# A decoder layer on eight cores: first products in plain fp32, freely placed score and second products, the gate power on GpSimd, and a new order of all items

### Which function is being tuned?

```python
def layer(x, ctx):                      # x, ctx: (64, 128, 256) fp32, 64 sequences
    # 1: causal self-attention, 16 heads of 64, position bias from R = X @ Wr + br (10 per head)
    Q, K, V, R = X @ Wq + bq, X @ Wk, X @ Wv, X @ Wr + br
    D[n, t, p] = b_nd[n, t - p] if t >= p else 0
    logits = Q @ K.T / sqrt(64) + causal(0, -1e9) + einsum("bhtn,ntp->bhtp", R, D)
    x = layernorm(x + (softmax(logits) @ V) @ Wproj + bproj)
    # 2: causal cross-attention to ctx, 16 heads of 16
    x = layernorm(x + xattn(x, ctx, ctx))
    # 3: mixture of 8 experts (256 -> 128 -> 256), the 2 best of each token
    vals, idx = top_k(x @ w_gate.T, 2); gates = scatter(softmax(vals), idx)
    h = gelu(einsum("th,eih->tei", x, w_fc))
    x = layernorm(x + einsum("tei,ehi,te->th", h, w_proj, gates))
```

### Which lines change?

R/0, R/1, Q/0 and K/0 of group 0 are taken as plain fp32 matmuls of the staged weights and the raw tokens, ahead of any split; the refill of those stages, and of the raw tokens, waits for them. Loads are issued in another order, the second token tile and the wv halves at places of the table. The score pair and the second-product pair of a step stand in the table as SCORE and WEIGH. The power of the gate moves from ScalarE's Exp to GpSimd's `pow`. The Toeplitz table's rounding moves partly to ScalarE, and its sign into the subtraction of `C`. The order of all items is new. The diff, cut to its core:

```diff
@@ STEPS @@
-    -7: ("SPLIT/0@0 XS@0", "", "CONST@0 SPLIT/1@0 SPLIT/2@0 RS/0@0 SPLIT/3@0"),
-    -6: ("SPLIT/4@0", "", "R/0@0"),
-    -5: ("R/1@0", "C/0@0", "C/1@0 XS@1"),
-    -4: ("K/0@0", "", "SPLIT/5@0"),
-    -3: ("", "K/1@0", "RS/1@0"),
-    -2: ("C/2@0 SPLIT/6@0 Q/0@0", "", "R/2@0 C/3@0"),
-    -1: ("V/0@0 RS/2@0", "", "R/3@0 C/4@0 Q/1@0 RS/3@0"),
-    0: ("", "", "R/0@1 C/5@0 K/2@0 RS/0@1"),
...
-    66: ("WO/1@3 WOT/1@3", "X2L/0@3 MO/3@2 ST@2 RT/0@3", "LN2/1@3 GA/0@3 GATE/0@3 GX/0@3 FC/0@3 MON@2 X2L/1@3"),
-    67: ("", "MOT@2 X2T/1@3", "FC/1@3 FC/2@3 GT/0@3 GX/1@3 RT/1@3 GB/0@3 FC/3@3 GA/1@3 GATE/1@3 LN3@2 GB/1@3 FC/4@3"),
+    -7: ("XS@0 RS/0@0 R/0@0 SPLIT/0@0 SPLIT/1@0 CONST/0@0 LW/5@0 CONST/1@0 SPLIT/2@0 R/1@0", "", ""),
+    -6: ("Q/0@0 RS/1@0 C/0@0", "RS/2@0 LW/6@0", ""),
+    -5: ("R/2@0", "SPLIT/3@0", ""),
+    -4: ("C/1@0", "C/2@0 SPLIT/4@0", "Q/1@0 R/3@0"),
+    -3: ("K/0@0", "LX@0 C/3@0", "SPLIT/5@0 K/1@0"),
+    -2: ("", "C/4@0", "SPLIT/6@0"),
+    -1: ("", "SCORE Q/2@0 K/2@0", ""),
+    0: ("V/0@0", "XS@1 RS/3@0 C/5@0", "Q/3@0"),
+    1: ("SCORE C/6@0 R/0@1", "R/1@1 RS/0@1", ""),
+    2: ("V/1@0 C/7@0 K/3@0 WEIGH", "", "LDX@0"),
+    3: ("SCORE SPLIT/7@0 SPLIT/8@0 C/0@1", "C/1@1 V/2@0", ""),
...
+    66: ("X2L/0@3 MO/2@2 RT/0@3", "", "MO/3@2 WOT/1@3 GA/0@3"),
+    67: ("FC/0@3 FC/1@3", "MON@2 X2T/1@3 LN2/1@3", "GX/1@3 GATE/0@3 GT/0@3 FC/2@3 X2L/1@3 RT/1@3 GB/0@3 GB/1@3"),
     68: (
+        "HG/0@3 FC/3@3 GB/2@3 FC/4@3",
+        "FC/5@3 GA/1@3 GATE/1@3 HG/1@3 GT/1@3 HG/2@3 MO/0@3 GB/3@3 MOT@2 GB/4@3 FC/6@3 GB/5@3 HG/3@3",
+        "HG/4@3 MO/1@3 FC/7@3 GB/6@3 MO/2@3 HG/5@3 MO/3@3 LN3@2 HG/6@3 MON/0@3 MO/4@3 GB/7@3 HG/7@3 ST@2 "
+        "ST/0@3 MOT/0@3 MO/5@3 MON/1@3 MO/6@3 MOT/1@3 LN3/0@3 ST/1@3 LN3/1@3 MO/7@3",
...
+DIRECT = (("R", 0, 0), ("R", 1, 0), ("Q", 0, 0), ("K", 0, 0))
...
+                if n == EARLY - 2:
+                    sp.wait_ge(pe["R"], 2)
+                elif n == EARLY - 1:
+                    sp.wait_ge(pe["Q"], 1)
                 sp.dma_start(stage(n), split_w[n][0]).then_inc(ld_w[stage_of(n)], 16)
...
+                if g == 1 and what == "XS":
+                    sp.wait_ge(pe["R"], 2)
+                    sp.wait_ge(pe["K"], 1)
...
+            load_raw(raw_users[0])
             load_w(0)
-            load_raw(raw_users[0])
             sp.dma_start(br_s[0:R3, :], br[:, :]).then_inc(ld_br, 16)
+            sp.dma_start(const[:, :], consts[:, :]).then_inc(ld_const, 16)
             sp.dma_start(c_s[0][0:R3, :], b_diag[:, :]).then_inc(ld_toep, 16)
-            sp.dma_start(const[:, :], consts[:, :]).then_inc(ld_const, 16)
+            load_w(1)
+            load_w(2)
             sp.dma_start(bq_s[:, :], bq[:, :]).then_inc(ld_bq, 16)
-            for n in range(1, 5):
-                load_w(n)
+            load_w(3)
+            load_w(4)
             sp.wait_ge(const_pool, 1)
             sp.dma_start(scratch[:, :].rearrange("k (t w) -> t k w", w=ROW)[:, :, 4 * T:ROW],
-                         c_s[1][:, 0:T].unsqueeze(1).to_broadcast([P, 8, T])).then_inc(pad_w, 16)
-            load_raw(raw_users[1])
...
-                    elif what == "SPLIT" and (EARLY - 4 <= n < EARLY - 2 or EARLY <= n < NW - 2):
+                    elif what == "SPLIT" and EARLY <= n < NW - 2:
                         load_w(n + 2)
+                    elif what == "LW":
+                        load_w(n)
+                    elif what == "LX":
+                        load_raw(raw_users[1])
...
+            def direct(it):
+                what, n, g = it
+                F = free_bank(it)
+                te.wait_ge(ld_xt, 16)
+                for k in range(KC):
+                    if what == "R" or k == 0 or what == "K":
+                        te.wait_ge(ld_w[0 if what == "R" else k + (1 if what == "Q" else 3)], 16)
+                    elif what == "Q":
+                        te.wait_ge(ld_w[2], 16)
+                    if what == "R":
+                        last = nc.tensor.matmul(F[0:R3, 0:N2], stage(0)[:, k, n * R3:(n + 1) * R3],
+                                                cols(raw, k, N2), start=k == 0, stop=k == KC - 1)
+                if what != "R":
+                    for j in range(2):
+                        c = 2 * n + j
+                        for k in range(KC):
+                            last = nc.tensor.matmul(F[:, j * N2:(j + 1) * N2],
+                                                    stage((1 if what == "Q" else 3) + k)[:, c * P:(c + 1) * P],
+                                                    cols(raw, k, N2), start=k == 0, stop=k == KC - 1)
+                last.then_inc(pe[what], 1)
...
+                if it in DIRECT:
+                    direct(it)
+                    return
+                if g == 0 and n == sum(d[0] == what for d in DIRECT) and what in first_use:
                     wait_split(te, first_use[what])
...
+            def place(it, t):
+                if it[0] == "SCORE":
+                    score_pair(t + 1)
+                elif it[0] == "WEIGH":
+                    weigh_pair(t - 2)
+                else:
+                    item(it)
             for t in range(FIRST, END):
                 first, second, third = table.get(t, ([], [], []))
-                for it in first:
-                    item(it)
-                if t % 2:
-                    score_pair(t + 1)
-                else:
-                    weigh_pair(t - 2)
-                for it in second:
-                    item(it)
+                for it in first + second:
+                    place(it, t)
                 turn(t)
                 for it in third:
-                    item(it)
+                    place(it, t)
...
+                elif what == "CONST" and n == 0:
+                    act.wait_ge(ld_toep, 16)
+                    nc.scalar.activation(toep[0:R3, :], c_s[0][0:R3, :], ACT.Copy).then_inc(const_act, 1)
+                    act.wait_ge(ld_const, 16)
+                    act.wait_ge(const_act, 1)
+                    nc.scalar.activation(y[0:R3, :], toep[0:R3, :].bitcast(F32), ACT.Copy,
+                                         scale=pick[0:R3, 4:5]).then_inc(const_act, 1)
                 elif what == "Q":
...
+                    if g == 0 and n == 0:
+                        wait_split(act, 3)
...
-                elif what == "GX":
-                    a, b = seqs(it)[0], seqs(it)[-1] + 1
-                    act.wait_ge(tops_ready, g + n + 1)
-                    nc.scalar.activation(gsc[:, 2 + a:2 + b], gsc[:, a:b], ACT.Exp).then_inc(gexp_ready, 1)
...
                     nc.vector.tensor_tensor(c_s[n % 2][:, :].rearrange("p (h t) -> p h t", h=4),
-                                            F[:, :].rearrange("p (h t) -> p h t", h=4),
-                                            cmask[:, :].unsqueeze(1).to_broadcast([P, 4, T]), ALU.add).then_inc(ev["C"], 1)
+                                            cmask[:, :].unsqueeze(1).to_broadcast([P, 4, T]),
+                                            F[:, :].rearrange("p (h t) -> p h t", h=4), ALU.subtract).then_inc(ev["C"], 1)
...
+            nc.gpsimd.memset(euler[:, :], EULER).then_inc(euler_set, 1)
...
+                elif what == "GX":
+                    a, b = seqs(it)[0], seqs(it)[-1] + 1
+                    pool.wait_ge(tops_ready, g + n + 1)
+                    nc.gpsimd.tensor_tensor(gsc[:, 2 + a:2 + b], euler[:, a:b], gsc[:, a:b], ALU.pow).then_inc(gexp_ready, 1)
```

More of the change, by code:

```diff
@@ L26 @@
 HALF = 8
+EULER = 2.718281828459045
 BY_SEQUENCE = ("WO", "WON", "WOT", "LN2", "X2T", "X2L", "RT", "GX", "GA", "GATE", "GT", "FC", "GB", "HG", "MO",
@@ L62 @@
[L62 to L124, removed]
-    66: ("WO/1@3 WOT/1@3", "X2L/0@3 MO/3@2 ST@2 RT/0@3", "LN2/1@3 GA/0@3 GATE/0@3 GX/0@3 FC/0@3 MON@2 X2L/1@3"),
-    67: ("", "MOT@2 X2T/1@3", "FC/1@3 FC/2@3 GT/0@3 GX/1@3 RT/1@3 GB/0@3 FC/3@3 GA/1@3 GATE/1@3 LN3@2 GB/1@3 FC/4@3"),
[19 rows of a table added]
+    12: ("", "WEIGH", ""),
@@ new lines @@
+    13: ("R/0@2 SCORE X1L@0", "", ""),
+    14: ("", "QX@0 WEIGH RS/0@2", ""),
+    15: ("V/3@1 SCORE", "", "R/1@2 C/0@2"),
+    16: ("VX@0", "RS/1@2 WEIGH", ""),
+    17: ("LDX@1 SCORE", "WP/0@1", ""),
+    18: ("WPN@1 WP/1@1 WPT@1", "C/1@2 LN1@1 WEIGH", ""),
+    19: ("R/2@2 C/2@2 SCORE X1T@1", "X1L@1 K/0@2", ""),
+    20: ("RS/2@2 Q/0@2", "C/3@2 WEIGH", ""),
+    21: ("C/4@2 SCORE", "R/3@2", "C/5@2 Q/1@2"),
+    22: ("WEIGH", "", ""),
+    23: ("CS@1 SCORE", "V/0@2", ""),
+    24: ("Q/2@2 WEIGH RS/3@2", "", "WON@0 K/1@2"),
@@ new lines @@
+    25: ("WO@0 WOT@0", "LN2@0 SCORE QX@1", "C/6@2 X2L@0 X2T@0"),
+    26: ("K/2@2 LDX@2 GX@0 RT@0", "WEIGH", "Q/3@2"),
+    27: ("K/3@2", "C/7@2 XS@3 SCORE GA@0 V/1@2", ""),
+    28: ("V/2@2 V/3@2 WEIGH GATE@0", "", "R/0@3"),
+    29: ("", "RS/0@3 SCORE R/1@3", ""),
+    30: ("KX@1 WEIGH", "", ""),
+    31: ("Q/0@3 C/0@3 C/1@3", "SCORE", ""),
+    32: ("", "GT@0 VX@1 WEIGH", "WP/0@2"),
+    33: ("", "SCORE", "WP/1@2"),
```

(110 more changed lines are left out.)

3 lines of the change are left out of this document (1 added, 2 removed), and 12 rows, old and new, of the table STEPS.

### What did one profiled run look like?

How to read it: one execution, slowest core, us unless ns; L and a number is a source line. 1 busy time by engine, 2 the same in 40 slices (tenths; PEclk the granted TensorE clock), 3 DMA queues, 4 the chain that set the end, 5 groups by cost and what they waited for, 6 DMA issues and landing times.

```text
span 368.7 us, 8510 instructions; the slowest of 8 cores (359.9 to 368.7 us)
## 1 busy us (share of the span) xinstructions
PE 326.9 (89%) x2864; PEld 296.5 (80%) x2864; DVE 239.9 (65%) x981; ACT 213.9 (58%) x703; POOL 119.9 (33%) x130
## 2 busy tenths in 40 slices
PE   0277689999899999999899999999988898999994
PEld 0266679898897879889789999988877887888994
DVE  1576586776756597576678754857466768866444
ACT  2345276674667277566736984666469547954400
POOL 2043222431335133432422533522333643262022
PEclk9999989999999999999999999999999999998579
DMA  7967765556310124231011132140000000000000
GB/s 178 262 197 190 229 204 167 161 169 186 93 59 1 59 87 146 86 116 59 1 60 57 62 113 59 58 144 2 0 3 0 2 3 3 28 2 1 30 0 28
DMA packets 20055, 30.45 MB, mean 83 GB/s; under 512 B 2230, under 2 KB 9910, under 8 KB 20014
## 3 DMA queue, kind: packets, MB, share of 16 engines
q1 hardware_dynamic: 20014, 29.93, 26.9%
HBM read 19.96 MB, written 9.96 MB: 81 GB/s over the span
## 4 chain that ended last, share of the span: by engine, by line
PE 63%; issue 8%; ACT 8%; DVE 7%; DMA 5%; POOL 5%; SPq 3%; POOLq 0%; DVEq 0%
PE ps_f L544 10%; PE ps_f L545 9%; PE ps_f L546 9%; PE ps_t L747 7%; PE ps_s L732 7%; PE ps_mo L589 6%; ACT prob L871 4%; PE ps_av L770 3%; POOL prob L1285 3%; DMA vx<-in_wk 3%; PE ps_mo L575 3%; DMA bias<-bias_scratch 2%; PE ps_av L776 2%; PE ps_f L630 2%; PE ps_s L575 2%
## 5 line engine op out<-in xcount | busy, mean ns | idle before, releaser
L871 ACT ACTIVATE prob<-prob,low 128x128 f32<-128x128 f32 x256 | 99.9, 392 | 66.6 <-DVE low L1185 66.4
L1285 POOL TENSOR_TENSOR prob<-prob,inv 128x512 f32<-128x512 f32 x64 | 67.3, 1052 | 161.6 <-DVE inv L1194 161.4
L1205 DVE COPY prob_t<-ps_t 128x512 f32<-128x512 f32 x64 | 43.9, 686 | 26.4 <-PE ps_t L747 26.2
L871 ACT ACTIVATION_READ_ACCUMULATOR prob<-prob,low 128x1 f32 x256 | 47.9, 187 | 0.0
L747 PE MATMUL ps_t<-const,prob 128*128 128x128 f32 x256 | 40.6, 281 | 5.2 <-POOL prob L1285 4.7
L1185 DVE CUSTOM_DVE_ANT_0 prob<-ps_s,bias 128x128 f32<-128x128 f32 x128 | 29.5, 286 | 15.4 <-PE ps_s L732 10.3
L747 PEld LDWEIGHTS ps_t<-const,prob 128*128 128x128 f32 x256 | 28.0, 140 | 13.0 <-POOL prob L1285 9.5
L1185 DVE CUSTOM_DVE_ANT_0 prob<-ps_s,const 128x128 f32<-128x128 f32 x128 | 29.3, 284 | 4.5 <-PE ps_s L732 4.3
L589 PE MATMUL ps_mo<-wp_s,at 128*128 128x256 f32 x128 | 29.4, 382 | 0.0
L630 PE MATMUL ps_f<-toep,r_st 120*128 120x256 f32 x64 | 14.5, 323 | 13.6 <-DVE r_st L990 9.7
L589 PEld LDWEIGHTS ps_mo<-wp_s,at 128*128 128x128 f32 x128 | 23.7, 190 | 3.4
(11 more groups left out here) (183 smaller groups left out, 932.7 us busy)
## 6 DMA issues: line engine op xcount, KB each, us to landing
bias_scratch<-c_s SPq DMA_DIRECT2D x32, 256.0 KB, 2.1
bias<-bias_scratch SPq DMA_DIRECT2D x32, 256.0 KB, 3.5
raw<-in_x_t SPq DMA_DIRECT2D x4, 256.0 KB, 4.7
at<-in_wv SPq DMA_DIRECT2D x2, 512.0 KB, 8.0
raw<-in_ctx_t SPq DMA_DIRECT2D x4, 256.0 KB, 3.4
wp_s<-in_wproj SPq DMA_DIRECT2D x1, 1024.0 KB, 9.3
x<-in_wfc_t SPq DMA_DIRECT2D x4, 256.0 KB, 4.4
xn<-in_x SPq DMA_DIRECT2D x4, 256.0 KB, 3.4
```

Of the source, the lines that this page charges most:

```text
L871: nc.scalar.activation(p[:, h * T:(h + 1) * T], p[:, h * T:(h + 1) * T], ACT.Exp, bias=low[k % 2][:, h:h + 1], scale=-1.0, accum_out=total ...
L1205: nc.vector.tensor_copy(prob_t[k % 2][:, :], TP[:, :]).then_inc(prob_out[kind], 1)
L1285: nc.gpsimd.tensor_tensor(p, p, inv[k % 2][:, :].unsqueeze(2).to_broadcast([P, 4, T]), ALU.mult).then_inc(normed[kind], 1)
```

### How fast was the old version?

| | |
|---|---|
| device time, 3 runs | 368.72, 373.77, 386.15 us |
| the profiled execution | 370.52 us, span 368.7 us |
| TensorE busy | 326.9 us, 89% of the span |
| VectorE, ScalarE, GpSimd busy | 239.9, 213.9, 119.9 us |
| spans of the cores | 359.9 to 368.7 us |

### Faster or slower?

Faster: a run takes 5.2% less time than it did.

The changed kernel takes 352.1 us (median of 4 runs, 351.65 to 352.51). Against the kernel before, run beside it, the ratio is 0.948 [0.937, 0.960]. In the later jobs of the experiments the kernel before took 368.45 to 369.23 us, against which 352.1 us is a ratio of 0.954 to 0.956, at the upper end of that interval. The profiled executions took 370.52 us before and 352.43 us after, with spans of 368.7 and 350.6 us: 18.1 us less. On the page TensorE is busy 322.0 us (92% of the span) instead of 326.9 us (89%).

The account below looks back on a forecast made before the run. The prediction took TensorE to bound the kernel once attention runs, leaving gains only at the two ends: 370.5 us, minus 4 for the opening, minus 3 for the tail, makes 363.5 us, range 356 to 371.

Parts of the forecast that it names:

- The opening: Up to the first score: R evicted right away, Q/0 and K/0 without splits; 5 us won, taken as 4 us net.
- fp32 products: Opening: 0.5 us each against about 0.35 us for three split ones; twelve add about 2 us, partly in idle time.
- The new order can't shorten TensorE's work from 80 to 320 us: Middle of the kernel: TensorE is nearly always busy at the full clock there, so gains lie only at the two ends.
- The tail: After 332 us: fewer waits in front of TensorE, which bounds there at half clock; taken as 3 us won.
- the case that the clock stays up: Tail: if the idle stretch closes too and the clock stays up, as much as 8 us won.
- nearly idle from 335 to 337.4 us: Tail: TensorE was said to stand nearly idle then, before running at half clock, busy 9.86 of 10 us.
- The gate power: Tail: on GpSimd it removes four table loads of 1.28 us each from ScalarE; fewer waits give 1 to 2 us.

Follow-up runs that it names:

- joined kernels: The changed kernel with the new order only up to step 3 or step 18 and the old order after it: 371.1 us and 364.7 us.

### Why was the prediction right in its direction and far too small?

The forecast was 363.5 us, with a range of 356 to 371; measured were 352.1 us, below the range, at a ratio of 0.948 [0.937, 0.960]. The main cause of the outcome is the new order of the items together with the two edits that it needs, the plain fp32 products at the start and the gate power on GpSimd near the end. It gains 9.0 us up to tile 19 of the 64 softmax tiles: TensorE idles 15.2 us instead of 24.7 ahead of tile 3, and uses that time for work that stood behind it. And it gains 9.4 us from tile 47 on, most of it because TensorE keeps its clock: with the old order put back in the last steps alone (from step 63) the kernel took 363.5 us, with a granted clock of 0.56 instead of 1.00 from 330 to 340 us.

- **The opening: right as far as it was followed.** Its step was that R is evicted at once and Q/0 and K/0 need no split weight, so that the first score comes 5 us earlier, 4 us net of dearer fp32 products. The first score product starts at 26.68 instead of 31.71 us, the first mask, behind the split of a weight on VectorE, 3.2 us earlier (29.92 instead of 33.09 us), and tile 3 4.7 us earlier. K/0 was expected near 18 us and starts at 22.88 us, behind other products. With the four first products as split products again the kernel took 357.7 us, so the plain fp32 products are worth 5.5 us; without them tile 3 comes no earlier than in the kernel before. What was missed is that the opening's gain doesn't stand by itself. With the new opening and the old order from step 4 on, TensorE idled 6.8 us from tile 3 to 19 instead of 1.5, the lead of 4 us at tile 3 was gone at tile 47, and the kernel took 371.1 us.
- **"The new order can't shorten TensorE's work from 80 to 320 us": the step that failed first.** It put everything between the two ends at nothing. From tile 3 to tile 19 (57 to 134 us before) the new order gained 4.3 us, from tile 47 to tile 63 another 2.7 us. The work is not the same there: from tile 3 to 19 TensorE has 646 matmul records instead of 662 and is busy 71.2 us instead of 73.9, since more is done ahead of tile 3, and it idles 1.5 us instead of 3.1. From tile 47 to 63 it has 578 records instead of 596, as 19 more stand behind tile 63, and idles 3.7 us instead of 5.4. Of the gain behind the opening the order up to step 18 does most: the kernel with the new order up to there took 364.7 us, against 371.1 us with it up to step 3 and 361.5 us up to step 46. These differences are more than the gain itself. The joined kernels also lose time that neither the kernel before nor the changed one does: from tile 19 to 47 124.0 and 124.1 us, against 122.5 and 122.8 us.
- **The tail: the right mechanism, taken at the wrong chance.** The forecast named 8 us for the case that the clock stays up and took 3. It stayed up, and from tile 63 to the end the kernel gained 6.7 us (39.9 to 33.2), with 19 more matmul records in it. The clock is nearly all of that: core 1 of the kernel before, which kept a granted clock of 1.00, took 33.5 us for the same stretch, against 39.9 us on core 7. The half-clock stretch of core 7, products 0.21 us apart instead of 0.11, was 17 us long. The forecast also took TensorE to be nearly idle from 335 to 337.4 us before; the trace shows only 0.43 us of idle time there, among router products of 8 and 16 columns and expert products of 128.
- **The gate power: the term that was mis-sized most.** It was given 1 to 2 us, since TensorE and not ScalarE bounded the tail. With the exponential on ScalarE again the changed kernel took 366.0 us, 14 us more. The four table loads are 5.1 us of ScalarE's time, 1.28 us each. The Trainium skill, "ScalarE: Activation LUTs", section "What ACT_TABLE_LOAD costs", states about 1283 ns for one, and the trace agrees. They opened an idle stretch of 2.89 us on TensorE, and behind it the clock halved. That most of the loss is the clock is shown by 24 products that nobody reads, put into that stretch: 355.4 us, with the granted clock back at 1.00 from 340 to 350 us instead of 0.50. Some 10 of the 14 us are the clock, the rest is the wait itself and the filler.
- **The two don't add.** The old last steps with the gate power on GpSimd took 363.5 us, the new ones with the exponential on ScalarE 366.0 us; only both together gave 352.1 us. Each alone leaves a thin or idle stretch ahead of some 15 us of dense work, and in the profiled executions of both the clock halved behind it on all eight cores.
- **fp32 products.** They were put at 0.5 us each at full clock, from two that took 1.03 us. In the changed kernel they follow each other every 0.43 us at full clock and every 0.85 us at half (14.34 to 17.03 us). TensorE was idle at the latter time in the kernel before, from 11.5 to 21.2 us.

What stays open: which of the thin spots in the old last steps lowers the clock. Sixteen filler products at two of them moved the fall from 329 to 336 us and left the time at 361.0 us, against 361.5 us without. It also stays open what the joined kernels lose from tile 19 to 47, the join itself or the old order with the gate power on GpSimd. And the changed kernel has a fall left: on its slowest core the granted clock was 0.83 from 310 to 320 us, and tile 47 to 63 took 69.1 us, against 66.9 us on the five cores without it.

### What carries over to other kernels?

Cost an idle stretch of TensorE by what follows it, and not by its length: 2.89 us of idle time ahead of the tail's dense products cost about 14 us here, of which a filler without any use gave back 10. Where the profile shows a granted clock below 1.00 near the end, look for what stands in front of it, first of all a table switch or a chain over several engines. A core of the same execution that kept its clock tells what that is worth. And count what a faster opening leaves idle, not only when its first result comes: here the same opening stood for a lead of 9 us or of 1 us at tile 19, depending on the order of the fifteen steps behind it.

### What did the runs show of the hardware that was not expected?

- Cores that run the same program part at the clock. With the old order from step 47 on, core 2 kept a granted clock of 1.00 from 330 to 350 us and had a span of 351.5 us, core 0 had 0.59 and 359.7 us. The Trainium skill ("TensorE: Matmul & The Clock Gate", section "What's actually happening") lets a clock gate pass all or half of the pulses by how busy the array has been. The steps of 0.11 and 0.21 us are in the ratio of its 2.4 and 1.2 GHz.
- In the opening the products of 256 columns are 0.21 us apart until 24.3 us before, and the fp32 ones 0.85 us until about 17.5 us after, about twice what they take later, while the profile's granted clock reads 1.00 from 10 to 30 us in both kernels. At the start the distance of the products has to be read, and not that row.
- Useless work can speed a kernel up: 24 matmuls of 256 columns took 3 us and saved 10.
